# Two attention stages and an FFN on one core: rope and maxima that read PSUM, norms in pairs, and a new order of the FFN work

### Which function is being tuned?

```python
x = x + layernorm(attention_A(layernorm(x)))      # 16 heads of 8, mixed before and after the softmax
y = layernorm(x)
for i in range(6):                                # x, y: 8 sequences x 512 tokens x 128
    y = attn_layer(shift_tokens(y), Wqkv[i], q_scale[i], k_scale[i], Wo[i]) + y
    y = ffn_layer(shift_tokens(y), ln_g[i], ln_b[i], W1[i], b1[i], W2[i], b2[i]) + y
x = x + layernorm(y)

def attn_layer(x, Wqkv, qs, ksc, Wo):             # 16 heads of 64, windows of 32 and the window before
    q, k, v = heads(x @ Wqkv)
    q = q / max(norm(q), 1e-12) * qs              # norms per head
    k = k / max(norm(k), 1e-12) * ksc
    q = q * cos * scale + rotate_half(q) * sin * scale
    k = k * cos / scale + rotate_half(k) * sin / scale
    p = softmax(where(mask, -big, 8 * q @ k.T))
    return (p @ v) @ Wo

def ffn_layer(x, g, bln, W1, b1, W2, b2):
    xn = (x - mean(x)) / sqrt(var(x) + 1e-5) * g + bln
    a, gate = split(xn @ W1 + b1)                 # 341 columns each
    return (a * gelu(gate)) @ W2 + b2
```

### What was edited?

Units: odd units (k) are projected into Q1, which they share with the values, even ones (q) into Q0; the copy of a unit to SBUF is gone, and rope and the squares read PSUM. Norms: the maximum with 1e-24 leaves VectorE; ScalarE does it by a Relu and the bias of the logarithm, for two units at once in every second step. Maxima: the row maxima of the scores are written beside the scores in PSUM and read there. FFN: the normalisation moves from GpSimd to VectorE; the hidden products, the Gelu with its table loads, the second product and the weight splits stand in other steps, and VectorE does its part of them ahead of the maximum of a step rather than behind it. The loops of ScalarE, VectorE and GpSimd over the passes are laid out in full, as those of TensorE and of the queue were before.

```diff
...
-            raw = sb("raw", [P, 2, 512], bctx)
-            sq = sb("sq", [P, 512], bctx)
+            sq = sb("sq", [P, 2, 512], bctx)
             ss = sb("ss", [P, 4, 8], bctx)
...
                             copy_in((it + 2) % BATCH, base)
-                        if k == 4 and not first:
-                            pool.wait_ge(ln_f[3], base)
-                            pool.tensor_tensor(xs[:, :, :], xs[:, :, :], mv[:, :, 0:1].to_broadcast([P, TILES, DIM]),
-                                               ALU.subtract).then_inc(S["xc"], 16)
-                            pool.wait_ge(S["xc"], base)
-                            pool.tensor_tensor(xs[:, :, :], xs[:, :, :],
-                                               rstd[:, :].unsqueeze(2).to_broadcast([P, TILES, DIM]),
-                                               ALU.mult).then_inc(S["xn"], 16)
...
-                with pool.Fori(1, ITERS - 1) as it:
+                for it in range(1, ITERS - 1):
...
-                    at_least(pe, S["max"], base + 1)
+                    if base >= 0:
+                        pe.wait_ge(S["xlo"], base + 16)
+                        at_least(pe, S["xr"], base - 4)
...
-                    exact_product(Q0[:, :], xsT, WINDOW + t * P, P, parity, lo).then_inc(S["qk"], 1)
+                    exact_product((Q0, Q1)[c % 2][:, :], xsT, WINDOW + t * P, P, parity, lo).then_inc(S["qk"], 1)
                 def project_v(t, half, parity, xsT):
...
-                            pe.wait_ge(S["raw"], n)
+                            at_least(pe, S["rope"], n - 1)
+                            if c % 2:
+                                pe.wait_ge(S["vev"], 8 * it + 3 + k // 2)
                             project(n, tt, c, parity, xsT)
                         if not tail:
                             at_least(pe, S["exp"], 4 * (base + k))
...
                         if front and c % 2 == 0:
-                            pe.wait_ge(S["vev"], 8 * it + 2 + k // 2)
+                            pe.wait_ge(S["rope"], n)
                             project_v(tt, c // 2, parity, xsT)
                         if k % 4 == 2 and not (first and t == 0) and not (tail and t > 0):
...
                             if k == 2 and (tail or last):
-                                pe.wait_ge(S["xw"], base - 16)
-                            elif k == 2:
+                                pe.wait_ge(S["xr"], base - 4)
+                            elif k == 2 or (first and k == 6):
                                 pe.wait_ge(S["xlo"], base + 32)
                             elif first:
-                                at_least(pe, S["xr"], base + 4 * (t - 1))
+                                pe.wait_ge(S["xr"], base + 4 * (t - 1))
+                            elif k == 6:
+                                pe.wait_ge(S["ge"], base - 12)
+                            elif k == 10:
+                                pe.wait_ge(S["u"], base - 12)
                             else:
-                                pe.wait_ge(S[{6: "xnT", 10: "ge", 14: "u"}[k]], base)
+                                pe.wait_ge(S["xw"], base)
                             layer = layer_of(it - 1) if k == 2 else layer_of(it)
                             pe.wait_ge(S["wo_in"], 16 * (layer + 1))
...
-                        elif k == 5:
+                        elif k == 4:
...
+                        elif k in (5, 6, 7):
+                            i = k - 5
                             if i == 0:
                                 pe.wait_ge(S["fw"], 16 * (layer_of(it - 1) + 1))
                                 pe.wait_ge(S["xnT"], base)
+                            elif i == 1 and not tail:
+                                pe.wait_ge(S["xr"], base + 4)
+                            else:
+                                pe.wait_ge(S["ge"], base - 16 + 4 * i)
                             hidden(i, HID, S["gate"])
-                        elif k in (11, 12, 13):
-                            i = k - 11
-                            if i:
+                        elif k in (9, 10, 11):
+                            i = k - 9
+                            if i == 0:
+                                pe.wait_ge(S["ge"], base)
+                            elif i == 1 and not tail:
+                                pe.wait_ge(S["xr"], base + 8)
+                            else:
                                 pe.wait_ge(S["u"], base - 16 + 4 * i)
-                            elif tail:
-                                pe.wait_ge(S["ge"], base)
-                            else:
-                                pe.wait_ge(S["xr"], base + 8)
                             hidden(i, 0, S["aa"])
-                        elif k == 15:
-                            if not tail:
-                                pe.wait_ge(S["xr"], base + 12)
+                        elif k == 12:
...
-                def raw_copy(n, c):
-                    act.wait_ge(S["qk"], n + 1)
-                    at_least(act, S["rope"], n - 1)
-                    nc.scalar.copy(raw[:, c % 2, :], Q0[:, :]).then_inc(S["raw"], 1)
...
-                def rsqrt(n, t, c):
+                def rsqrt(n, t, half):
+                    u = slice(2 * half, 2 * half + 2)
                     act.wait_ge(S["ss"], n + 1)
-                    nc.scalar.activation(lg[:, c, :], ssc[:, c, :], ACT.Ln, scale=NORM_SCALE).then_inc(S["lg"], 1)
+                    nc.scalar.activation(ssc[:, u, :], ss[:, u, :], ACT.Relu, bias=low[:, :],
+                                         scale=1.0).then_inc(S["over"], 2)
+                    act.wait_ge(S["over"], n + 1)
+                    nc.scalar.activation(lg[:, u, :], ssc[:, u, :], ACT.Ln, bias=low_scaled[:, :],
+                                         scale=NORM_SCALE).then_inc(S["lg"], 2)
                     act.wait_ge(S["lg"], n + 1)
-                    nc.scalar.activation(inv[:, t % 2, c, :], lg[:, c, :], ACT.Exp, bias=log_scale[:, :],
-                                         scale=-0.5).then_inc(S["rsq"], 1)
+                    nc.scalar.activation(inv[:, t % 2, u, :], lg[:, u, :], ACT.Exp, bias=log_scale[:, :],
+                                         scale=-0.5).then_inc(S["rsq"], 2)
                 def square(n, c):
-                    at_least(act, S["ss0"], n)
-                    act.wait_ge(S["raw"], n + 1)
-                    nc.scalar.activation(sq[:, :], raw[:, c % 2, :], ACT.Square).then_inc(S["sq"], 1)
+                    act.wait_ge(S["qk"], n + 1)
+                    at_least(act, S["ss"], n - 1)
+                    nc.scalar.activation(sq[:, c % 2, :], (Q0, Q1)[c % 2][:, :], ACT.Square).then_inc(S["sq"], 1)
                 def body(it, first=False, last=False, tail=False):
...
                         if front:
-                            raw_copy(n, c)
-                        if not tail and not (last and k > 12):
-                            rsqrt(n - 1, (k + 3) // 4, (k + 3) % 4)
+                            square(n, c)
+                        if k % 2 == 0 and not tail and not (last and k > 12):
+                            rsqrt(n - 1, (k + 3) // 4, (0 if k % 4 == 2 else 1))
+                        if k == 4 and not first:
+                            layernorm_rstd(nc, mv, eps, log_var, rstd, ln_f[1], ln_f[2], ln_f[3], base - 16, 16)
+                        elif k == 5 and not first:
+                            act.wait_ge(S["xnt"], base)
+                            act.wait_ge(S["fw"], 16 * (layer_of(it - 1) + 1))
+                            nc.scalar.activation(xnT[:, :], YB[:, :], ACT.Identity, bias=fw[:, FW_G + 1:FW_G + 2],
+                                                 scale=fw[:, FW_G:FW_G + 1]).then_inc(S["xnT"], 16)
+                        elif k == 9 and not first:
+                            m = HCH[2][1]
+                            act.wait_ge(S["ge"], base)
+                            nc.scalar.activation(gel[:, 0:2, :], gel[:, 0:2, :], ACT.Gelu).then_inc(S["act"], 8)
+                            nc.scalar.activation(gel[0:m, 2, :], gel[0:m, 2, :], ACT.Gelu).then_inc(S["act"], 8)
+                            nc.scalar.preload_act_table_set(EXP_LN)
+                        elif k in (13, 14) and not tail and not last:
+                            copy_xs(base, (k - 13,))
                         if not tail:
                             act.wait_ge(S["nms"], base + k + 1)
...
                                                      scale=inv[:, t % 2, 2 * (c // 2), head:head + 1],
                                                      accum_out=sums_b[:, k % 2, unit:unit + 1]
                                                      ).then_inc(S["exp"], 1)
...
+                        if k == 3 and not first:
+                            act.wait_ge(S["xr"], base)
+                            xa = X[:, bass.ds(TILES * ((it - 1) % BATCH), TILES), :]
```

(160 more changed lines are left out.)

3 lines of the change are left out of this document (removed).

### What does the profiler show before the change?

The page is one execution under the profiler, slowest core; times in us unless marked ns, Lnnn a source line. Parts: engine busy times, 40 slices in busy tenths (PEclk is TensorE's granted clock), DMA queues, the critical chain, the costliest instruction groups (busy, mean ns, idle before and its releaser), DMA issues. The chain is left out here.

```text
span 5438.7 us, 139457 instructions
## 1 busy us (share of the span) xinstructions
PE 4945.7 (91%) x45920; PEld 3491.5 (64%) x45920; DVE 4847.6 (89%) x10385; ACT 3964.4 (73%) x12306; POOL 2752.9 (51%) x2605
## 2 busy tenths in 40 slices
PE   7999999978999999999999999999999999998997
PEld 5666666656666666666666666666666666666665
DVE  7888888879999999999999999999999999999997
ACT  3444444448888888888888888888788888888885
POOL 5555555545555555555555555555555555555553
PEclk9999999989999999999999999999999999999998
DMA  1000000001111111111111111111111111111111
GB/s 44 3 3 3 3 3 3 3 25 43 41 40 41 40 46 43 35 46 40 49 40 41 40 38 51 35 46 40 41 40 49 40 38 43 35 50 40 41 38 52
DMA packets 106119, 188.94 MB, mean 35 GB/s; under 512 B 20064, under 2 KB 26976, under 8 KB 105056
## 3 DMA queue, kind: packets, MB, share of 16 engines
q1 hardware_dynamic: 105440, 180.50, 12.2%
HBM read 25.23 MB, written 4.19 MB: 5 GB/s over the span
## 5 line engine op out<-in xcount | busy, mean ns | idle before, releaser
L734 POOL TENSOR_TENSOR pr<-pr,rs 128x384 f32<-128x384 f32 x768 | 634.8, 827 | 1511.0 <-DVE rs L1182 1511.0
L1026 ACT ACTIVATE pr<-SB,nms,inv 128x96 f32<-128x96 f32 x3072 | 1280.9, 427 | 141.6 <-DVE nms L1173 75.0
L718 POOL TENSOR_TENSOR rot<-rot,t 128x512 f32<-128x512 f32 x768 | 998.3, 1300 | 7.7 <-DVE t L1134 7.7
L1132 DVE TENSOR_TENSOR rot<-raw,tab 128x512 f32<-128x512 f32 x768 | 684.9, 892 | 118.4 <-ACT raw L990 118.4
L780 PE MATMUL Q<-whi,xs_hi 128*128 128x512 f32 x1152 | 632.1, 549 | 138.8 <-DVE kT L1153 71.5
L723 POOL TENSOR_TENSOR rot<-rot,inv 128x512 f32<-128x512 f32 x384 | 400.7, 1043 | 547.0 <-ACT inv L1002 547.0
L1026 ACT ACTIVATION_READ_ACCUMULATOR pr<-SB,nms,inv 128x1 f32 x3072 | 611.3, 199 | 0.0
L1134 DVE TENSOR_TENSOR t<-raw,tab 128x512 f32<-128x512 f32 x768 | 564.6, 735 | 0.0
L824 PE MATMUL OB<-prT,v 96*64 96x64 f32 x12288 | 546.1, 233 | 0.6 <-ACT prT L1042 0.6
L796 PE MATMUL TB<-ident,rot 128*128 128x128 f32 x3072 | 539.7, 302 | 3.3 <-POOL rot L723 3.3
L1140 DVE TENSOR_REDUCE ss<-sq 128x8 f32<-128x512 f32 x768 | 518.8, 675 | 22.4 <-ACT sq L1008 21.5
(11 more groups left out here) (139 smaller groups left out, 11229.6 us busy)
## 6 DMA issues: line engine op xcount, KB each, us to landing
v<-vt SPq DMA_DIRECT2D x384, 192.0 KB, 2.5
v<-vt SPq DMA_DIRECT2D x384, 128.0 KB, 2.4
v<-vt SPq DMA_DIRECT2D x288, 64.0 KB, 1.9
stage<-in_next SPq DMA_DIRECT2D x47, 224.0 KB, 2.6
v<-vz SPq DMA_DIRECT2D x96, 64.0 KB, 1.9
fw<-in_fw SPq DMA_DIRECT2D x6, 537.0 KB, 3.6
wo<-in_wo SPq DMA_DIRECT2D x6, 512.0 KB, 4.4
x_scratch<-x1s SPq DMA_DIRECT2D x8, 256.0 KB, 2.0
```

The lines of the kernel that those rows point to most:

```text
L718: pool.tensor_tensor(rot[:, c, :], rot[:, c, :], t2[:, c % 2, :], ALU.add).then_inc(S["rot0"], 1)
L734: pool.tensor_tensor(pr[:, k % 2, :, :], pr[:, k % 2, :, :], rs[:, k % 2, :].unsqueeze(2).to_broadcast([P, 4, KEYS]), ALU.mult).then_inc(S ...
L1026: nc.scalar.activation(pr[:, k % 2, unit, :], SH[:, h, j * KEYS:(j + 1) * KEYS], ACT.Exp, bias=nms[:, k % 2, unit:unit + 1], scale=inv[:, ...
L1132: dve.tensor_tensor(rot[:, c, :].rearrange("p (h e) -> p h e", e=HD), heads, cos.to_broadcast([P, 8, HD]), ALU.mult)
```

### How long did it take before?

| | before |
|---|---|
| time, median of 3 (range) | 5433.24 us (5429.5 to 5438.38) |
| profiled execution, its own time | 5440.47 us |
| its span | 5438.7 us |
| mean granted TensorE clock | 0.955 |
| TensorE busy | 4945.7 us, 91% |
| VectorE busy | 4847.6 us, 89% |
| ScalarE busy | 3964.4 us, 73% |
| GpSimd busy | 2752.9 us, 51% |

### What did the forecast say?

VectorE and TensorE share the limit; with VectorE at 4.33 us a step, TensorE becomes it, at 5.15 instead of 5.47 us: 0.32 x 768 = 246 us saved, thus 5187 us, 8 times in 10 between 5030 and 5320.

### Faster or slower?

New time over old: 0.9825, so faster.

| | before | after |
|---|---|---|
| time, median (range) | 5435.81 us (5429.5 to 5438.64) | 5340.29 us (5336.55 to 5342.2) |
| ratio to before, 95% interval | | 0.9825 [0.9808, 0.9842] |
| span of the profiled execution | 5438.7 us | 5334.8 us |
| TensorE idle in the span | 5438.7 - 4945.7 = 493.0 us | 5334.8 - 4819.3 = 515.5 us |
| TensorE at 1.2 GHz, 2 x (1 - mean clock) x span | 2 x 0.045 x 5438.7 = 489 us | 2 x 0.036 x 5334.8 = 384 us |

The account below looks back on a forecast made before the run.

Parts of the forecast that it names:

- VectorE's work: In each step behind the first attention stage: 0.53 + 0.24 - 0.07 = 0.70 us less, leaving 4.33 us.
- the 692 of a like operation that reads PSUM: Rope multiplies on VectorE, 889 and 734 ns: an addition reading PSUM took 692 ns, so they could give 0.24 us.
- The step that failed: Steps behind the first attention stage: from 5.47 to 5.15 us, TensorE then the limit, saving 246 of VectorE's 538 us.
- set ScalarE aside as not the limit: ScalarE loses its raw copy and half of its logarithms, but was not the limit; no saving counted.
- The other side that was named: 384 odd steps: exposed value copy (589 ns) and matmul (549 ns) return 437 us, giving 5624 us; chance of slower 0.09.

### Why was the prediction wrong?

**The main cause.** TensorE did not get the time that VectorE gave up. It holds the step, and its idle time did not shrink: 0.45 us of a step before, 0.51 after (in 700 us), where the forecast left 0.13. Its old waits, for exponentials and copies (299 us in the stretch from 1300 to 5200 us), made way for new ones (344 us): 131 us for the normalised tile and 128 us for value copies, with 85 us left for the exponentials. So one part of the change gives as much as the whole. The norm maximum taken off VectorE, done alone on the kernel before, in pairs on ScalarE as the change has it, takes the kernel to 5341.33 us; the full change, to 5340.29 us. Reading units from PSUM and the new order of the FFN work bring nothing on top together, and each without the other costs 166 or 167 us: PSUM reading with the old order took 5508.4 us, the new order with the copies to SBUF 5506.98 us. Each needs the other, and how is read from TensorE's waits. An odd unit's product needs the bank that ScalarE's value copy has to clear. With PSUM reading and the old order, TensorE waits 398 us of 3900 us for it; two waits a pass make 307 us of this, one behind Gelu and its table load, one where the copy stands behind norms and normalisation. The new order brings the 398 us to 128 us. With the copies to SBUF, the new order makes TensorE wait 178 us for the normalised tile, which comes after rope on VectorE; reading PSUM, which shortens rope, brings this to 131 us. That Gelu's place makes the longest of the value waits is read from one trace; it was not moved by itself.

**VectorE's work: sized right.** The prediction took 0.70 us off VectorE's 5.03 us of work in a step and left 4.33. Measured: 563.46 / 131 = 4.30. The rope multiplies fell from 889 and 734 ns to 680 and 679, about the 692 of a like operation that reads PSUM. The maximum of the norms was mostly a wait for GpSimd. In the kernel before, VectorE can start it while GpSimd's addition runs (columns: start, duration):

```profile
3040.74 1.27 POOL L718 TENSOR_TENSOR rot<-rot,t 128x512 f32<-128x512 f32 x1
3041.32 0.71 DVE L1143 TENSOR_TENSOR ssc<-ss,least 128x8 f32<-128x8 f32 x1
...
3045.88 1.28 POOL L718 TENSOR_TENSOR rot<-rot,t 128x512 f32<-128x512 f32 x1
...
3047.40 0.17 DVE L1143 TENSOR_TENSOR ssc<-ss,least 128x8 f32<-128x8 f32 x1
```

The same instruction takes 0.71 us when it starts under the addition, and ends with it, and 0.17 us when it starts behind it. Over the whole trace, 614 of 767 start under a GpSimd operation and take 0.64 us on average; the other 153 take 0.17 us. The Trainium skill, "SBUF — State Buffer", section "Who interferes with whom", says that a VectorE instruction with two SBUF inputs contends with a GpSimd instruction that reads SBUF, and that the order of issue decides which one blocks; this trace agrees, with 0.71 against 0.17 us. So leaving out the maximum alone, 410 us in all, took only 305 us off VectorE: two other multiplies with both inputs in SBUF became longer.

**The step that failed: what of it comes through.** The prediction let the step fall to 5.15 us, where TensorE would hold it, so that 246 of the 538 us that it took off VectorE would come out. TensorE does hold it, but at 5.34 us. The forecast kept TensorE's 5.02 us of busy time and so left it 0.13 us of idle time in a step, with no term for new waits of TensorE and none for its clock. Measured in the 700 us, it is busy for 4.83 us and idle for 0.51. The term that failed is the idle time: 0.38 us a step too small, with busy time 0.19 us too large against it. It also set ScalarE aside as not the limit, but ScalarE's exponentials and value copies end 213 of the 344 us that TensorE waits in the changed kernel. TensorE's idle time was never VectorE's slowness alone: over the whole span it was 493 us before and 515 us after. The waits that fell (exponentials 191 to 85 us; unit and raw copies 108 us to none) came back as 131 us for the normalised tile and 128 us for value copies. Nor does the time follow VectorE's busy time: leaving out the maximum in the kernel before took 305 us off VectorE and saved 192 us; moving it into three ScalarE instructions for two units took 242 us off and saved 100; the whole change took 570 us off and saved 95.

**The other side that was named.** The prediction's strongest counter was that an odd unit waits for a value copy behind the exponentials, for 437 us. The mechanism is there: 128 us of waiting in 3900 us of the changed kernel, 253 us when the transposes ahead of it were freed, 398 us with the old order. It was priced as a case in which the change loses and not as a term of the sum. The other new wait, of the transposes that moved into the step that makes their tile, no sentence named.

**The clock.** While TensorE waited 2.85 us for the normalised tile, its granted clock fell; over the next 6.8 us it was 0.54 on average, so mostly at 1.2 GHz, and the same transposes took 1.11 instead of 0.66 us. With 24 spare matmuls in that wait the kernel took 5253.29 us, 87 us less than without. So a wait of TensorE can cost more than its own length. The Trainium skill, "TensorE: Matmul & The Clock Gate", section "What's actually happening", says that the array's clock is gated by how busy it has been and is 1.2 or 2.4 GHz; the trace agrees, with 0.54 behind the wait and 1.00 before it and 6.8 us later.

**What stays open.** Why pairs on ScalarE save 93 us less than leaving out the maximum, both in the kernel before: TensorE is idle as long (422 and 424 us), but 555 instead of 241 us at 1.2 GHz, and the three instructions stand ahead of the exponentials of every even step. That it is their place was not tried. Nor is it known what shortened TensorE's busy time by 126 us in the changed kernel, with the same matmuls: it was at 1.2 GHz for 384 us instead of 489 us, and half of that difference, 53 us, is the most that the clock can account for. How much each of the two new waits would cost without the other in the changed kernel is only partly known: freeing the transposes alone gave 26 us, and the value wait was not taken away alone.

### What carries over to other kernels?

Where two engines are each some 90% busy, work taken off one does not come out of the time as such (here 95 us of 570): list the other's waits by what ends them, before and (by the new program order) after, and price every new one. Two parts of a change that look independent can each be a loss alone and nothing together; a table of four corners shows it where undoing one part misleads. And where the granted clock drops after a wait, give the wait spare work; what that gave here was 87 us.

### What did the runs show of the hardware that was not expected?

Work that computes nothing made the kernel faster: 24 extra matmuls (2.15 us a pass) saved 87 us, as the mean granted clock rose from 0.964 to 0.985. And equal idle time of TensorE came with very different clocks: 424 us idle at a mean clock of 0.977, and 422 us idle at 0.948, in waits that were fewer and longer.
